# Cross-attention scores as three products of halves in four row tiles, with keys and queries kept on chip and six score banks

## What was changed

The scores of a step become twelve matmuls that contract 32 rows: three products (high keys with high queries, low with high, high with low), each for four heads, one head in each row tile of 32 rows and each head into a bank of its own. Keys and queries stay where ScalarE and VectorE write them (`kst`, `qst`), and the trips through DRAM and the copies within SBUF are gone. The scores take six banks as three pairs in turn, so that the scores of a step may start when the first pair of the step before has been read; values have bank 6 alone and units bank 7 alone. The ring of probabilities grows from 6 to 10 tiles. A unit is no longer split in three between scores but follows the second scores of two steps whole, and the values of two steps follow the first. VectorE drains the values at the end of a group of four steps instead of one step later. The sums and projections at the end of a batch are moved to fit.

```diff
+SCORED = ((0, 0), (1, 0), (0, 1))
+RING = 10
...
+def key_place(kb, u):
+
+    return 4 * kb + (FIRST_KEYS.index(u) if kb == 0 else u) + 1
+
+
+def pair_of(e):
+
+    return (e + 2) % 3
+
+
+def score_at(i, h):
+
+    return 2 * pair_of(2 * i + h // 2) + h % 2
+
+
+def unit_bank(kb, u):
+
+    return 7 if kb else (6, 7, 4, 5, 6, 7, 6, 7)[u]
+
+
+def emptied_before(kb, u):
+
+    if (kb, u) == (1, 0):
+        return "vev", 4
+    return ("klo", 4 * kb + u) if 0 < u < 5 else ("vev", 4 * kb + u - 4)
...
+SIDE = {127 + 2 * g: ("finish", 0, g) for g in range(4)}
+SIDE |= {135 + 2 * t: ("project", 0, t) for t in range(4)}
+CLOSING = {250 + 2 * g: g for g in range(3)}
+LAST_BANKS = (7, 6, 7, 6)
+LAST_EMPTIED = (("okr", 8), ("flag", 1), ("x2", 5), ("x2", 6))
+
+
+def value_turns():
+
+    turns, waiting = [], []
+    for k in range(STEPS // 2):
+        waiting += [2 * k - 2, 2 * k - 1] if k else []
+        turns.append([] if k in SIDE else waiting)
+        waiting = waiting if k in SIDE else []
+    return turns
+
+
+VALUES = value_turns()
+SUMMED = {254 + 4 * g: g for g in range(4)} | {502 + 4 * g: 4 + g for g in range(3)}
+SHARED = {256 + 4 * g: g for g in range(4)} | {503 + 4 * g: 4 + g for g in range(3)}
+ROOTS = {256 + 4 * g: g for g in range(4)} | {503 + 4 * g: 4 + g for g in range(3)}
+JOINED = {271 + 4 * t: t for t in range(4)}
...
-        kscr = nc.dram_tensor("kscr", [2, 4, 128, 2, 512], F16).ap()
-        qscr = nc.dram_tensor("qscr", [8, 128, 2, 512], F16).ap()
...
-        qst = sb("qst", [128, 16, 512], F16, s1)
-        kst = sb("kst", [128, 2, 16, 512], F16, s1)
+        qst = sb("qst", [128, 2, 4, 2, 512], F16, s1)
+        kst = sb("kst", [128, 2, 4, 2, 512], F16, s1)
...
-        pt = sb("pt", [128, 6, 2, 512], F32, s1)
+        pt = sb("pt", [128, RING, 2, 512], F32, s1)
...
-            def k_move(kb, g):
-                j = kb % 2
-                e.wait_ge(S["klo"], 4 * kb + g + 1)
-                if kb > 1:
-                    e.wait_ge(S[f"kr{g}"], 16 * (kb - 1))
-                e.dma_start(kscr[j, g], khl[:, g % 2]).then_inc(S[f"kw{g}"], 16)
-                e.wait_ge(S[f"kw{g}"], 16 * (kb + 1))
-                if kb > 1:
-                    e.wait_ge(S["sc"], 2 * (16 * (kb - 2) + 4 * g + 3) + 2)
-                e.dma_start(kst[0:64, j, 4 * g:4 * g + 4, :],
-                            kscr[j, g].rearrange("(h r) t k -> (r t) h k", h=4)).then_inc(S[f"kr{g}"], 16)
-                e.wait_ge(S[f"kr{g}"], 16 * (kb + 1))
-                e.dma_start(kst[64:128, j, 4 * g:4 * g + 4, :],
-                            kst[0:64, j, 4 * g:4 * g + 4, :]).then_inc(S[f"ku{g}"], 16)
...
+            def free_unit(kb, u):
+                if kb == 0:
+                    e.wait_ge(S["klo" if u < 6 else "vev"], (3, 4, 1, 2)[u - 4])
+                else:
+                    name, value = emptied_before(kb, u)
+                    e.wait_ge(S[name], value)
+
+            def whole(kb, u):
+                free_unit(kb, u)
+                unit(kb, u, 0, 9, unit_bank(kb, u))
...
-                e.wait_ge(S[f"kr{g}"], 16)
-                e.wait_ge(S[f"ku{g}"], 16)
-                e.wait_ge(S[f"qx{g}"], 64)
+                e.wait_ge(S["klo"], 4)
+                e.wait_ge(S["qlo"], g + 1)
                 if g:
                     e.wait_ge(S["maxs"], g)
-                for h in range(4):
-                    p = e.matmul(ps[:, h, :], kst[:, 0, 4 * g + h, 0:128], qst[:, 4 * g + h, :], start=True, stop=True)
+                for n, (ki, qi) in enumerate(SCORED):
+                    for r in range(4):
+                        p = e.matmul(ps[:, r, :], kst[32 * r:32 * r + 32, 0, g, ki, 0:128],
+                                     qst[32 * r:32 * r + 32, 0, g, qi, :], start=n == 0, stop=n == 2)
                 p.then_inc(S["max1"], 1)
                 queries(1, g)
...
             def values(i):
                 kb, g, ch, n = i // 16, i // 4 % 4, i % 4, i // 4
-                if ch == 0 and n > 1:
-                    e.wait_ge(S["oac"], n - 1)
-                    what, b, x = SIDE.get(4 * n - 2, ("", 1, 0))
-                    if b == 0:
+                if i == 0:
+                    e.wait_ge(S["vev"], 3)
+                elif ch == 0:
+                    e.wait_ge(S["oac"], n)
+                    what, b, x = SIDE.get(2 * n + 1, ("", 0, 0))
+                    if what:
                         e.wait_ge(S["okr" if what == "finish" else "x2"], x + 1)
                 e.wait_ge(S["ex"], 2 * i + 2)
                 e.wait_ge(S["vev"], 4 * kb + ch + 1)
                 for h in range(4):
                     c = (4 * g + h) * 32
-                    p = e.matmul(ps[32 * h:32 * h + 32, 4 + n % 2, :], vt[:, kb % 2, ch, c:c + 32],
-                                 pt[:, (2 * i + h // 2) % 6, h % 2, :], start=ch == 0, stop=ch == 3)
+                    p = e.matmul(ps[32 * h:32 * h + 32, 6, :], vt[:, kb % 2, ch, c:c + 32],
+                                 pt[:, (2 * i + h // 2) % RING, h % 2, :], start=ch == 0, stop=ch == 3)
                 if i in ON_PE:
-                    at = bank(("finish", 1, g)) if ch == 2 else 6 + BANK_OF["finish", 1, g] % 2
+                    if ch == 2:
+                        e.wait_ge(S["vev"], 128)
+                        e.wait_ge(S["okr"], 4 + g)
                     for h in range(4):
-                        p = e.matmul(ps[32 * h:32 * h + 32, at, :], ones[:, 0:32], pt[:, (2 * i + h // 2) % 6, h % 2, :],
+                        p = e.matmul(ps[32 * h:32 * h + 32, 7, :], ones[:, 0:32], pt[:, (2 * i + h // 2) % RING, h % 2, :],
                                      start=ch == 2, stop=False)
                 p.then_inc(S["av"], 1)
 
+            def scores(i):
+                b, kb, g, ch = i // 256, i // 16, i // 4 % 4, i % 4
+                if ch == 0:
+                    e.wait_ge(S["klo"], max(key_place(kb, x) for x in range(g + 1)))
+                if i:
+                    e.wait_ge(S["ex"], 2 * i - 1)
+                for n, (ki, qi) in enumerate(SCORED):
+                    for r in range(4):
+                        p = e.matmul(ps[:, score_at(i, r), :], kst[32 * r:32 * r + 32, kb % 2, g, ki, ch * 128:ch * 128 + 128],
+                                     qst[32 * r:32 * r + 32, b, g, qi, :], start=n == 0, stop=n == 2)
+                        if n == 2 and r % 2:
+                            p.then_inc(S["sc"], 1)
...
-            for i in range(STEPS):
-                b, kb, g, ch = i // 256, i // 16, i // 4 % 4, i % 4
-                if ch == 0:
-                    e.wait_ge(S[f"kr{g}"], 16 * (kb + 1))
-                    e.wait_ge(S[f"ku{g}"], 16 * (kb + 1))
-                    if kb % 16 == 0:
-                        e.wait_ge(S[f"qx{g}"], 64 * (b + 1))
-                for half in range(2):
-                    if i:
-                        e.wait_ge(S["ex"], 2 * i - 1 + half)
-                    for h2 in range(2):
-                        h = 4 * g + 2 * half + h2
-                        for r in range(0, 128, 32):
-                            p = e.matmul(ps[r:r + 32, 2 * half + h2, :],
-                                         kst[:, kb % 2, h, ch * 128 + r:ch * 128 + r + 32], qst[:, h, :], start=True,
-                                         stop=True)
-                    p.then_inc(S["sc"], 1)
-                    n = 2 * (i % 2) + half
-                    what, b_, x = SIDE.get(i - i % 2, ("", 0, 0))
-                    if n == 1 and what == "finish":
-                        finish(b_, x)
-                    if n < 3 and kb < 31 and i > 1:
-                        u = i % 16 // 2
-                        if n == 0:
-                            at = bank((kb + 1, u))
-                        unit(kb + 1, u, 3 * n, 3 * n + 3, at)
-                    if what == "project":
-                        if n == 0:
-                            side = beside((what, b_, x))
-                        project(b_, x, n, n + 1, side)
-                if i % 2 and i < STEPS - 1:
-                    if i > 1:
-                        values(i - 2)
-                    values(i - 1)
-            values(STEPS - 3)
+            for k in range(STEPS // 2):
+                scores(2 * k)
+                what, b, x = SIDE.get(k, ("", 0, 0))
+                if what:
+                    e.wait_ge(S["oac"], (k - 1) // 2)
+                if what == "finish":
+                    finish(b, x)
+                elif what == "project":
+                    project(b, x, 6)
+                for i in VALUES[k]:
+                    values(i)
+                scores(2 * k + 1)
+                if 0 < k < 248:
+                    whole(k // 8 + 1, k % 8)
+                if k in CLOSING:
+                    finish(1, CLOSING[k])
...
-                    if i > 2:
-                        e.wait_ge(S["av"], i - 2)
-                        e.wait_ge(S["add"], added(i - 3))
```

(72 more changed lines are left out.)

95 lines of the change are left out of this document (18 added, 77 removed).

## What the kernel has to compute

```python
x = x + cross_attention(layernorm(x), ctx_768, mask)     # 16 heads of 32, 8192 context rows per batch
q = (x @ Wq).reshape(B, N, 16, 32).transpose(0, 2, 1, 3)
k = (context @ Wk).reshape(B, M, 16, 32).transpose(0, 2, 1, 3)
v = (context @ Wv).reshape(B, M, 16, 32).transpose(0, 2, 1, 3)
scores = jnp.einsum('bhid,bhjd->bhij', q, k) * 32 ** -0.5
scores = jnp.where(context_mask[:, None, None, :], scores, -max)
out = jnp.einsum('bhij,bhjd->bhid', softmax(scores), v)
x = x + out.transpose(0, 2, 1, 3).reshape(B, N, 512) @ Wo
```

## The kernel as it stood

| | |
|---|---|
| median of 3 runs | 1919.81 us (1919.7 to 1920.45) |
| profiled execution, its span | 1915.6 us |
| TensorE busy | 1841.6 us (96%) |
| VectorE busy | 1706.8 us (89%) |
| ScalarE busy | 1457.6 us (76%) |
| mean DMA rate | 102 GB/s |
| mean granted TensorE clock | 0.992 |

### Profiler output for the unedited kernel

The page is one execution under the profiler, slowest core; times in us unless marked ns, Lnnn a source line. Parts: engine busy times, 40 slices in busy tenths (PEclk is TensorE's granted clock), DMA queues, the critical chain, the costliest instruction groups (busy, mean ns, idle before and its releaser), DMA issues.

```text
span 1915.6 us, 56880 instructions
## 1 busy us (share of the span) xinstructions
PE 1841.6 (96%) x24652; PEld 812.1 (42%) x24652; DVE 1706.8 (89%) x1530; ACT 1457.6 (76%) x1660; POOL 45.9 (2%) x57
## 2 busy tenths in 40 slices
PE   8999999999999998999999999999998989998895
PEld 4444444444444443334444444444442445556431
DVE  6899999999999999979999999999998588788655
ACT  2699999999988987869998888989987465555121
POOL 2000000000000000000000000000000000001103
PEclk9999999999999999999999999999999999999998
DMA  8333333333333333322333333333333000005795
GB/s 262 119 95 100 105 98 101 106 106 106 101 95 98 99 84 101 111 68 78 90 101 84 84 90 90 96 90 96 89 79 122 24 1 1 2 1 207 245 307 165
DMA packets 113773, 196.21 MB, mean 102 GB/s; under 512 B 10352, under 2 KB 64624, under 8 KB 113520
## 3 DMA queue, kind: packets, MB, share of 16 engines
q1 hardware_dynamic: 110528, 183.33, 32.6%
q0 software_dynamic: 2560, 8.39, 1.3%
q10 hardware_dynamic: 432, 0.79, 0.1%
HBM read 109.63 MB, written 50.33 MB: 84 GB/s over the span
## 4 chain that ended last, share of the span: by engine, by line
PE 40%; DVE 40%; issue 15%; ACT 3%; DMA 1%; POOL 1%; DVEq 0%; POOLq 0%; SPq 0%; ACTq 0%
DVE dacc L1881 31%; PE ps L1217 8%; PE ps L1464 7%; PE ps L1116 4%; PE ps L1113 4%; PE ps L1306 3%; PE ps L1244 2%; DVE wsm L1824 2%; DVE wsm L2203 2%; PE ps L1346 2%; PE ps L1201 2%; PE ps L1269 2%; PE ps L1153 1%; PE ps L1301 1%; PE ps L1315 1%
## 5 line engine op out<-in xcount | busy, mean ns | idle before, releaser
L1733 ACT ACTIVATE pt<-ps,bias 128x1024 f32<-128x1024 f32 x1024 | 1096.9, 1114 | 182.0 <-PE ps L1464 99.2
L1881 DVE TENSOR_TENSOR dacc<-dacc,pt 128x2048 f32<-128x2048 f32 x496 | 1135.0, 2288 | 42.9 <-ACT pt L1733 16.2
L1464 PE MATMUL ps<-qst,kst 128*32 128x512 f16 x8192 | 620.7, 380 | 12.1 <-ACT pt L1733 10.1
L1217 PE MATMUL ps<-pt,vt 128*32 128x512 f32 x4096 | 485.1, 592 | 0.0
L1464 PEld LDWEIGHTS ps<-qst,kst 128*32 128x32 f16 x8192 | 211.6, 97 | 367.1 <-issue 153.4
L1116 PE MATMUL ps<-wsm 128*32 128x512 f16 x4608 | 314.9, 380 | 0.0
L1113 PE MATMUL ps<-wsm 128*32 128x512 f16 x4464 | 305.7, 379 | 0.0
L1217 PEld LDWEIGHTS ps<-pt,vt 128*32 128x32 f32 x4096 | 123.9, 110 | 211.0 <-issue 145.7
L1116 PEld LDWEIGHTS ps<-wsm 128*32 128x32 f16 x4608 | 125.4, 97 | 125.7 <-issue 3.2
L1113 PEld LDWEIGHTS ps<-wsm 128*32 128x32 f16 x4464 | 120.8, 97 | 121.0 <-issue 2.0
L1824 DVE SCALAR_TENSOR_TENSOR wsm<-ps,wsm 128x512 f16<-128x512 f32 x126 | 86.0, 683 | 8.1 <-ACT wsm L1549 8.0
(11 more groups left out here) (229 smaller groups left out, 1231.2 us busy)
## 6 DMA issues: line engine op xcount, KB each, us to landing
kst<-kscr SPq DMA_DIRECT2D x132, 256.0 KB, 3.5
kscr<-wsm SPq DMA_DIRECT2D x126, 256.0 KB, 3.5
kst<-kst SPq DMA_DIRECT2D x124, 256.0 KB, 3.4
wsm<-in_ctx SPq DMA_DIRECT2D x31, 768.0 KB, 5.3
wx<-in_gate SPq DMA_DIRECT2D x10, 512.0 KB, 8.2
wx<-in_fc SPq DMA_DIRECT2D x10, 512.0 KB, 9.5
wx<-in_proj SPq DMA_DIRECT2D x10, 512.0 KB, 9.2
qst<-qscr SPq DMA_DIRECT2D x32, 128.0 KB, 3.2
```

What stands on the lines that cost most here:

```text
L1217: p = e.matmul(ps[32 * h:32 * h + 32, 4 + n % 2, :], vt[:, kb % 2, ch, c:c + 32], pt[:, (2 * i + h // 2) % 6, h % 2, :], start=ch == 0, st ...
L1464: p = e.matmul(ps[r:r + 32, 2 * half + h2, :], kst[:, kb % 2, h, ch * 128 + r:ch * 128 + r + 32], qst[:, h, :], start=True, stop=True)
L1733: e.activation(pt[:, (2 * i + half) % 6], ps[:, 2 * half:2 * half + 2, :], ACT.Exp, bias=bias[:, 4 * kb + ch:4 * kb + ch + 1], scale=SCORE ...
L1881: e.tensor_tensor(own_heads, own_heads, probs, ALU.add).then_inc(S["add"], 1)
```

## Forecast, written ahead of the run

The prediction took VectorE to bound the loop, with some 30 us of idle time winnable; half to two thirds of that plus 2 us at the start made 17 us less, about 1903 us, range 1885 to 1975 us.

## Measured

The edit saved 0.71% of the run time.

The changed kernel takes 1905.9 us in the median of four runs (1904.47 to 1907.47), beside 1919.76 us for the kernel before: a ratio of 0.9929, with a 95% interval of 0.9915 to 0.9943, so 0.7% faster. The profiled execution has a span of 1905.5 us, 10.1 us less than the one before; what follows accounts for these 10.1 us, and the other 3.8 us between the medians lie in neither of the two traces.

The account below looks back on a forecast made before the run.

Parts of the forecast that it names:

- VectorE sets the pace, and at most 30 us of its idle time can be won: Cross-attention loop: VectorE paces; its work stays, so only idle time, 60 us in 100 to 1500, returns; some 30 winnable.
- the gaps counted as going with every addition: VectorE in the loop: small gaps, 7.6 us before 141 additions, 28 us over 512, taken as not winnable.
- TensorE is freed by 0.3 us a step: Loop scores: twelve matmuls a step instead of sixteen, at 76 ns each, provided four row tiles overlap as column tiles do.
- The strongest way to the other side: TensorE runs empty at four row/column tile switches in two steps: 1.2 us against 0.6 saved, about 2070 us; slower 0.34.
- Half to two thirds of the 30 us come back in the loop: Loop term of the forecast: that share of VectorE's winnable idle time is recovered.
- 2 to 3 us less at the start: Before the loop: gain from ending the moves of keys and queries through DRAM, which are off the loop's path.
- One bank of values is covered by the lead of the scores: Loop values: one bank makes TensorE wait for each drain, which the scores' lead should cover; no size given.

## Looking back

### Why the prediction was right in its total and wrong in a main step

The time forecast, 1903 us, lies 3 us from the 1905.9 us measured, but it was reached in part by a wrong way, and that it came so close is luck: the sum took 15 to 20 us from the loop and 2 us from the start, and the traces show 10.8 us and nothing (the medians lie 13.9 us apart).

**The cause of the gain.** The kernel got 0.7% faster by its order of work, not by its scores. In the profiled executions 8.6 us of the loop's 10.8 us came from 48 steps at the end of the first batch (161.7 us before, 153.1 after): there TensorE had 4.7 us less work (3 to 4 us of it, by runs of the old kernel, because the four projections run in one piece each and no longer in quarters between the scores), waited 2.2 us less, and lost 1.7 us less to its lower clock. The steady loop gave 4.2 us in its later part, where VectorE's 43.57 us for sixteen steps became TensorE's 43.41 us, and lost 1.6 us in its early part, where TensorE had set 43.09 us before. The first sixteen steps and the last sixteen nearly cancel (+2.2 and -1.9 us).

**VectorE sets the pace, and at most 30 us of its idle time can be won.** Right for most of the loop before: from about step 110 on sixteen steady steps take 43.57 us, VectorE's own pace (up to step 96 they took TensorE's 43.09 us), and the drain moved to the end of the group, alone, brought them to 43.09 us. But the idle time did not lie evenly: 18 of VectorE's 60 us between 100 and 1500 us stood in the 48 steps at the end of the first batch. And the gaps counted as going with every addition were not fixed. An addition that follows another directly starts 2.40 us after it, and one that a small instruction follows holds VectorE for 2.21 us; the drain's new place gives two more pairs of additions in eight steps a small instruction between them, and VectorE's own pace falls to 42.8 us. That was measured with one of the three score products left out, which lets VectorE set the pace (42.78 us for sixteen steps). The prediction counted the drain's move for nothing, and it is worth 10.4 us in the old kernel's steady loop. The Trainium skill, in VectorE: DVE Perf Modes, section Rules for kernel authors, says of chained instructions: "Minimize op *count*, not sems". This trace differs: the same instructions in another order, with their waits met by then, are 0.19 us shorter at each addition, and the measurement decides.

**TensorE is freed by 0.3 us a step.** This is the step that failed. It took 76 ns for a score matmul, a group's busy time by its count; that busy time holds the tail of each group, in which the next one already runs. From start to start a matmul costs 54 ns, so eight fewer in two steps save 0.43 us. The four passages between column and row tiles in two steps cost 0.47 us: the groups start 0.07 us before the end of the one ahead instead of 0.17 us, and the sum of two steps rose from 5.386 to 5.427 us. So TensorE was not freed but slowed by 0.3 us in sixteen steps, and it, not VectorE, sets the pace after. A kernel of the same order and banks shows it: the changed kernel with sixteen score matmuls in column tiles instead of twelve in row tiles (its scores contract the wrong rows, so only its time counts) ran sixteen steps in 43.09 us, and the whole about 8 us faster (ratios to before 0.9887 and 0.9929). The four row tiles do run together: twelve matmuls take 0.76 us with their passage, no more per matmul than column tiles. The Trainium skill, in TensorEngine Tiling (Array Packing), section Key Properties, says that changing the tiling mode drains TensorE; the trace agrees, at about 0.12 us for a passage.

**The strongest way to the other side: passages of up to 0.3 us, and 2070 us.** The mechanism was there, and its size was 0.12 us, about four tenths of what that bound allowed. It ate the saving whole and no more.

**Half to two thirds of the 30 us come back in the loop.** The loop gave 10.8 us, less than the 15 to 20 us forecast, and mostly from a place that the prediction did not look at, the 48 steps at the end of the first batch. In the kernel before TensorE was busy there for 154.7 us, 1.7 us of them an estimate for 3.4 us at the lower clock, and idle for 7.0 us, 6.1 us of them before the four sums until a bank had been drained; in the changed kernel it was busy for 148.3 us and idle for 4.8 us. Of the 4.7 us of work saved, some 3 to 4 us go with the projections in one piece. From start to start the four took 16.9 us in quarters and 14.5 us whole, and in the old kernel, made whole along with a later place of the sums, they brought TensorE's busy time in these steps from 154.4 to 150.5 us with the early drain, and from 156.1 to 152.8 us with the early drain and earlier values. A quarter between scores needs a passage to whole-array matmuls and back, and 24 passages fewer at 0.12 us are 2.9 us, an estimate from the passages of the steady loop. The place of the sums is not the cause: eight steps later in the old kernel, alone, they left 160.6 us and TensorE idle for 7.4 us, and eight steps earlier in the changed kernel 154.8 us. Nor are the early drain (166.4 us with it alone in the old kernel; 155.1 us in the changed kernel without it) or the row tiles (153.5 us with column tiles). With drain, later sums and whole projections together the old kernel still needed 160.9 us, as TensorE then stood idle for 10.4 us, 5.9 us of them before values until VectorE had drained their bank. What keeps that wait short in the changed kernel, which has only one bank for values, and where the last 1 us or so of the work went, was not separated: every variant with 153 to 155 us has the new order of scores and values with six score banks, one bank of values, units and projections in one piece and the ring of ten. The parts of this set hang together: values put a step earlier in the old kernel, with its four score banks, let ScalarE run dry and cost 76 us or more.

**2 to 3 us less at the start.** Missed: no such gain is seen. In the two profiled executions the first exp came 0.6 us later, and single executions differ by more than that (64.5 to 68.9 us over all kernels, latest where TensorE ran at the lower clock for 6.8 us at about 17.5 us). TensorE was as busy there before as after (56.3 and 56.2 of the first 62 us), so the loads that went away were not what it waited for. The first sixteen steps then took 2.2 us more. About 1.7 us of that is the lower clock, at which TensorE ran for 3.4 us after two short waits for ScalarE: with column tiles in the same order, where the clock did not fall there, these steps took 38.75 us, as in the kernel before (38.73). The last sixteen steps took 1.9 us less; what shortened them was not separated.

**One bank of values is covered by the lead of the scores.** Right only with the early drain: in the steady loop TensorE has no gaps before values, but with the late drain sixteen steps took 44.58 us and the kernel was 42 us slower, by the ratios, than with the early one.

### What to carry to other kernels

Price a matmul by the distance from start to start in a gapless stretch, not by a group's busy time over its count, and add the passages between tile shapes: here four of 0.12 us in two steps ate eight matmuls. Where an engine that waits on its own last instruction sets the pace, put a small independent instruction between the two before cutting work elsewhere: here one moved drain was worth 10 us in the steady loop, once the values arrived in time. Keep a side job whole, too, where its pieces would need such passages. And count the work against time through the whole loop, since a stretch of a few steps at its end can hold most of a gain.

### What the runs showed of the hardware that was not expected

- A passage between column and row tiles on TensorE costs about 0.12 us (0.47 us for four), while four row tiles of 32 rows overlap fully: twelve matmuls of 512 columns start within 0.76 us, passage included. Sixteen quarters of projections between other matmuls took 16.9 us, the same work in four pieces 14.5 us.
- A VectorE addition of 128x2048 that waits for the addition just before it starts 2.40 us after it; an instruction that doesn't wait for it starts 2.21 us after it.
- TensorE's granted clock fell to 0.5 (1.2 GHz) for 3.4 us inside the loop after short waits: once after a wait of 2.51 us, and once after two of 1.27 and 1.21 us with a group of scores between them. Twelve unit matmuls then took 1.53 us instead of 0.82, and sixteen value matmuls 3.56 us instead of 1.92.
- Taking away three quarters of the loop's DMA (0.34 to 0.08 of the engines' time, 94 to 25 GB/s) hardly changed the durations of the loop's instructions: an addition took 2288 ns before and 2285 after, an exp 1114 and 1111, a value matmul 592 and 598.
